# A two-layer attention kernel: projections spread one by one at the start, idling calls and bias sums moved, inverse sums by transposes

**Trace summary.** The page is one execution under the profiler, slowest core; times in us unless marked ns, Lnnn a source line. Parts: engine busy times, 40 slices in busy tenths (PEclk is TensorE's granted clock), DMA queues, the critical chain, the costliest instruction groups (busy, mean ns, idle before and its releaser), DMA issues.

```text
span 593.2 us, 9384 instructions; the slowest of 8 cores (589.9 to 593.2 us)
## 1 busy us (share of the span) xinstructions
PE 543.7 (92%) x3296; PEld 478.6 (81%) x3296; DVE 462.5 (78%) x744; ACT 396.0 (67%) x615; POOL 372.5 (63%) x206
## 2 busy tenths in 40 slices
PE   0677997999999999999999999999988799999994
PEld 0556886889999999999999999999977597988973
DVE  4645689999989889989989988998954075677658
ACT  4423667767877877887787787787775526556544
POOL 6430004778988888898888887898899841334110
PEclk9999999999999999999999999999998989999998
DMA  8200687899978998998887998896896500000003
GB/s 225 94 1 1 177 269 194 174 211 209 207 186 210 217 216 206 219 204 205 228 198 190 229 218 201 224 222 150 223 213 182 178 1 1 2 1 1 1 1 141
DMA packets 36207, 92.39 MB, mean 156 GB/s; under 512 B 9152, under 2 KB 10816, under 8 KB 36160
## 3 DMA queue, kind: packets, MB, share of 16 engines
q1 hardware_dynamic: 36160, 91.79, 64.3%
HBM read 16.26 MB, written 8.39 MB: 42 GB/s over the span
## 4 chain that ended last, share of the span: by engine, by line
PE 72%; DVE 9%; SPq 5%; DMA 5%; POOL 4%; ACT 2%; issue 2%; DVEq 0%; ACTq 0%
PE psA L382 8%; PE psA L386 8%; PE psO L469 8%; PE psO L458 8%; PE psA L383 8%; PE psO L460 8%; PE l_ps L1073 5%; POOL pT L366 4%; SPq L276 3%; PE l_ps L1063 3%; PE l_ps L1116 2%; DMA cells<-in_x 2%; DVE cells L783 2%; DMA pT<-cells 2%; DVE cells L773 1%
## 5 line engine op out<-in xcount | busy, mean ns | idle before, releaser
L366 POOL TENSOR_TENSOR pT<-pT,ph 128x1024 fp32r<-128x1024 f32 x104 | 249.2, 2409 | 104.0 <-ACT ph L600 103.6
L773 DVE TENSOR_SCALAR_CACHE_REDUCE cells<-psA 128x1024 f32<-128x1024 f32 x128 | 154.2, 1205 | 31.9 <-PE psA L386 25.9
L783 DVE STREAM_TRANSPOSE cells<-cells 128x1024 f32<-128x1024 f32 x128 | 158.0, 1234 | 4.0 <-ACT cells L548 4.0
L600 ACT ACTIVATE ph<-pT 128x1024 fp32r<-128x1024 f32 x104 | 110.2, 1060 | 68.2 <-PE psO L460 51.6
L548 ACT ACTIVATE cells<-cells,nm 128x1024 f32<-128x1024 f32 x128 | 145.7, 1138 | 4.7 <-DVE nm L778 4.7
L458 PE MATMUL psO<-ph,gT_h 128*128 128x256 f32 x512 | 129.1, 285 | 3.6 <-ACT ph L600 3.6
L460 PE MATMUL psO<-ph,gT_l 128*128 128x256 f32 x512 | 127.6, 281 | 0.0
L382 PE MATMUL psA<-phi_h,th 128*128 128x512 f32 x256 | 102.3, 400 | 9.7 <-DVE phi_l L740 4.7
L458 PEld LDWEIGHTS psO<-ph,gT_h 128*128 128x128 f32 x512 | 97.0, 189 | 10.0 <-ACT ph L600 5.5
L386 PE MATMUL psA<-phi_l,th 128*128 128x512 f32 x256 | 101.4, 396 | 0.0
L460 PEld LDWEIGHTS psO<-ph,gT_l 128*128 128x128 f32 x512 | 96.9, 189 | 5.0
(11 more groups left out here) (189 smaller groups left out, 802.3 us busy)
## 6 DMA issues: line engine op xcount, KB each, us to landing
pT<-cells SPq DMA_DIRECT2D x512, 128.0 KB, 3.3
cells<-in_x SPq DMA_DIRECT2D x8, 512.0 KB, 10.4
xr<-in_x SPq DMA_DIRECT2D x8, 512.0 KB, 5.5
th_d<-th_out SPq DMA_DIRECT2D x6, 512.0 KB, 3.5
th<-th_d SPq DMA_DIRECT2D x6, 512.0 KB, 5.9
x_d<-xr SPq DMA_DIRECT2D x6, 512.0 KB, 3.2
l_xs<-x_d SPq DMA_DIRECT2D x6, 512.0 KB, 9.0
out_y<-l_xs SPq DMA_DIRECT2D x3, 512.0 KB, 3.1
```

The lines of the kernel that those rows point to most:

```text
L366: ins = pool.tensor_tensor(p, p.bitcast(F32), high.bitcast(F32), ALU.subtract)
L600: ins = act.activation(self.ph[:, m % 2, :, :].rearrange("p k (a q) -> p a k q", q=QB), self.turned(u, at).bitcast(F32), ACT.Copy)
L773: ts_(self.cell(n), self.score_tile(n), 1.0, None, ALU.mult, ALU.max, accum_out=self.mx[:, r % 2, c:c + 1]).then_inc(self.evaced, 1)
L783: dve.transpose(self.cell(n), self.cell(n)).then_inc(self.flipped, 1)
```

**Old kernel.**

| what | value |
|---|---|
| measured time, median of 3 | 595.94 us (595.89 to 610.1) |
| the profiled execution's own time / its span | 594.96 us / 593.2 us |
| TensorE (PE) busy | 543.7 us, 92% |
| VectorE (DVE) busy | 462.5 us, 78% |
| ScalarE / GpSimd busy | 396.0 / 372.5 us |
| chain that ended last, share on PE | 72% |
| the 8 idling calls (16 matmul records) | 21.76 us to 23.79 us |
| bias sums (12 records), start and length | 25.19 us, 1.50 us |
| first matmul of phi 0 | 27.02 us |
| first scores of cells 0, 1, 2, 3 | 34.58, 40.55, 46.49, 52.47 us |

**Computes.**

```python
def L0(x):                                    # x: 4 x 256 x 4096 after a group norm
    s = x * sigmoid(mean * cfc0 + std * cfc1) # a gate per channel, from the image's statistics
    theta, phi, g = (w @ s + b for w, b in ...)      # 128 x 256 weights each
    attn = softmax(theta.T @ phi, axis=-1)    # 4096 x 4096
    return s + out_w @ (g @ attn.T) + out_b
def L1(x):                                    # linear attention, 8 heads of 32, then a layer norm
    ...
x = x + L0(group_norm(x))
x = x + L1(group_norm(x))
```

**Modification.** The first four projections are phi 0, theta 0, phi 1, phi 2, and the lists behind them shift so that the last projection that a cell needs is followed by another one before that cell's scores. The bias sums stand behind phi 0 and no longer ahead of it; in phi 0 the waits for the high and low weights are taken per channel tile, and in all projections the pass with the low weights comes third. Eighteen idling calls stand ahead of the gate's result in place of eight. The inverse sums are no longer split into halves and spread with four matmuls of 256 columns, but by two fp32 transposes of a broadcast column.

```diff
-        self.zid = sb("zid", [P, 3 * P], F32R)
-        self.ident = self.zid[:, P:2 * P].bitcast(F32)
+        self.ident = sb("ident", [P, P])
...
-    BEFORE = (("phi", 0), ("phi", 1), ("theta", 0))
-    BETWEEN = ((("phi", 2), ("phi", 3)), (("phi", 4), ("phi", 5)), (("phi", 6), ("phi", 7)),
-               (("theta", 1),), (("g", 0), ("g", 1)), (("theta", 2),), (("theta", 3), ("g", 2)),
+    BEFORE = (("phi", 0), ("theta", 0), ("phi", 1), ("phi", 2))
+    BETWEEN = ((("phi", 3), ("phi", 4)), (("phi", 5), ("phi", 6)), (("phi", 7), ("theta", 1)),
+               (("g", 0),), (("g", 1),), (("theta", 2),), (("theta", 3), ("g", 2)),
...
-        def project(out, w, c):
-            for k in range(KT):
+        def project(out, w, c, first=False):
+            for k in range(KT):
+                if first:
+                    pe.wait_ge(self.wh_ready, k + 1)
                 pe.matmul(out, self.w_h[:, k, w, :], self.x_h[c][:, k, :], start=(k == 0), stop=False)
-                pe.matmul(out, self.w_l[:, k, w, :], self.x_h[c][:, k, :], start=False, stop=False)
-                ins = pe.matmul(out, self.w_h[:, k, w, :], self.x_l[c][:, k, :], start=False, stop=(k == KT - 1))
+                pe.matmul(out, self.w_h[:, k, w, :], self.x_l[c][:, k, :], start=False, stop=False)
+                if first:
+                    pe.wait_ge(self.wl_ready, k + 1)
+                ins = pe.matmul(out, self.w_l[:, k, w, :], self.x_h[c][:, k, :], start=False, stop=(k == KT - 1))
             return ins
+
+        def bias_sums():
+            for w in range(3):
+                for k in range(KT):
+                    ins = pe.matmul(psA[:, 3, w:w + 1], self.w_raw[:, k, w, :], self.ab[:, 1, k:k + 1],
+                                    start=(k == 0), stop=(k == KT - 1))
+            ins.then_inc(self.bias_mm, 1)
...
         def inverse(u):
-            pe.wait_ge(self.sums, u * 4 + 4)
+            pe.wait_ge(self.sums, u * 2 + 2)
...
             for t in range(2):
-                at = sh.zid[:, (1 - t) * P:(3 - t) * P]
-                pe.matmul(psM[:, 0, 0:UNIT], self.inv_h[:, t:t + 1].to_broadcast([P, P]), at, start=(t == 0), stop=False)
-                ins = pe.matmul(psM[:, 0, 0:UNIT], self.inv_l[:, t:t + 1].to_broadcast([P, P]), at,
-                                start=False, stop=(t == 1))
+                ins = pe.transpose(psM[:, 0, t * P:(t + 1) * P], self.dsum[:, 1, t:t + 1].to_broadcast([P, P]), sh.ident[:])
             ins.then_inc(self.inv_mm, 1)
...
-        keep_clock(pe, psM[:, 0, 0:P], sh.grp[:], sh.ident[:], 8)
+        keep_clock(pe, psM[:, 0, 0:P], sh.grp[:], sh.ident[:], 18)
         pe.wait_ge(self.ab_ready, 1)
-        for w in range(3):
-            for k in range(KT):
-                ins = pe.matmul(psA[:, 3, w:w + 1], self.w_raw[:, k, w, :], self.ab[:, 1, k:k + 1],
-                                start=(k == 0), stop=(k == KT - 1))
-        ins.then_inc(self.bias_mm, 1)
-        pe.wait_ge(self.wl_ready, KT)
-
         for what, c in self.BEFORE:
             projection(what, c)
+            if (what, c) == self.BEFORE[0]:
+                bias_sums()
...
-            elif i == 1:
-                dve.wait_ge(self.sums, u * 4 + 1)
-                ins = dve.reciprocal(self.dsum[:, 1, :], self.dsum[:, 0, :])
-            elif i == 2:
-                dve.wait_ge(self.sums, u * 4 + 2)
+            else:
+                dve.wait_ge(self.sums, u * 2 + 1)
                 if u >= 1:
                     dve.wait_ge(self.inv_mm, u)
-                ins = dve.tensor_copy(self.inv_h[:], self.dsum[:, 1, :])
-            else:
-                dve.wait_ge(self.sums, u * 4 + 3)
-                ins = tt(self.inv_l[:], self.dsum[:, 1, :], self.inv_h[:].bitcast(F32), ALU.subtract)
+                ins = dve.reciprocal(self.dsum[:, 1, :], self.dsum[:, 0, :])
             ins.then_inc(self.sums, 1)
```

More of the change, by code:

```diff
@@ L136, in __init__ @@
         self.dsum = sb("dsum", [P, 2, 2])
-        self.inv_h = sb("inv_h", [P, 2], F32R)
-        self.inv_l = sb("inv_l", [P, 2], F32R)
         with ExitStack() as early:
@@ L323, in pool @@
         pool.memset(sh.omean[:], 1.0 / C).then_inc(sh.consts, 1)
-        pool.memset(sh.zid[:].bitcast(F32), 0.0).then_inc(self.const_step, 1)
+        pool.memset(sh.ident[:], 0.0).then_inc(self.const_step, 1)
         pool.memset(sh.grp[:], 1.0 / GC).then_inc(self.const_step, 1)
         pool.wait_ge(self.const_step, 2)
-        pool.affine_select(out=sh.zid[:, P:2 * P], in_=sh.ident[:], compare_op=ALU.not_equal, fill=1.0, base=0,
+        pool.affine_select(out=sh.ident[:], in_=sh.ident[:], compare_op=ALU.not_equal, fill=1.0, base=0,
                            pattern=[[-1, P]], channel_multiplier=1).then_inc(sh.consts, 1)
@@ L398, in phi @@
                 pe.wait_ge(self.phil_ready, c - 1)
-            project(psO[:, c % 2, :], 1, c).then_inc(self.phi_mm, 1)
+            project(psO[:, c % 2, :], 1, c, c == 0).then_inc(self.phi_mm, 1)
         def theta(b):
@@ L846, in dve @@
             u, at = divmod(s - self.SUMS_AT, UNIT_CELLS)
-            if 0 <= at < 4 and 0 <= u < UNITS:
+            if 0 <= at < 2 and 0 <= u < UNITS:
                 inverse_sums(u, at)
```

**Forecast.** The prediction took TensorE to bound the steady part and its waits on its own evacuations the start. About 5.5 us there, 4 us from inverse sums and VectorE's part not fully counted made 9 to 9.5 us off 595.94: 586.8 us, range 583.5 to 591.5.

**Outcome.** Faster: a run takes 1.8% less time than it did.

The changed kernel takes 585.67 us (median of 4, 585.5 to 586.21) against 595.94 us before; the ratio is 0.9823 with a 95% interval of 0.9805 to 0.9841, so it is faster by 1.8%, some 10.3 us between the medians. In some executions the cores of a die ran at a lower granted clock and took longer (two of the four of the kernel before, 609.75 and 610.1 us), and every ratio in this text leaves such executions out.

The account below looks back on a forecast made before the run.

Parts of the forecast that it names:

- the bias sums cost 1.4 us wherever they stand: Start: the bias sums were taken to cost 1.4 us both ahead of phi 0 and behind it.
- the order of the projections: Start, cells 0 to 3: one projection behind each needed one cuts TensorE's idling from 6.3 to about 2.1 us, gaining 4.2 us.
- some 0.5 us of waiting at each of four cells: Cells 0 to 3: idling left after 1.4 us of matmuls against about 2.0 us from last matmul to score.
- the steady term: Inverse sums: two transposes for four matmuls save 0.29 us per unit, about 14 units where TensorE bounds: 4 us.
- nothing added to the steady path: Steady part: the change was claimed to add no work to the path there.
- the two VectorE operations taken away near 100 us: Near 100 us, where VectorE is busy: two tiny operations fewer per unit may give 0.5 to 1 us, not counted fully.
- the half clock would be mostly gone: Start: ten matmuls in 3.5 us at half clock cost some 1.6 us, expected mostly gone.
- phi 0 would start at 26.2 us instead of 27.0 us: Start: TensorE stays busy up to phi 0, which starts near 26.2 us instead of 27.0 us.
- The eighteen calls: Ahead of phi 0: eighteen idling calls instead of eight reach from 21.8 to about 26.1 us, keeping TensorE busy.
- The strongest way to a slower kernel: Bias sums delay phi 0's evacuation, half clock lasts longer, stores and transfers at 60 to 110 us swallow the gain: near 598 us.
- Its 5.5 us for the start: Start: order, earlier phi 0 and half clock mostly gone, with bias sums at unchanged cost, together about 5.5 us.

**Why the prediction came close in the total and missed in its parts.**

The prediction was 586.8 us; 585.67 us were measured, a gain of 10.3 us instead of 9.1 us. The direction and the main cause were right. The step that failed is that the bias sums cost 1.4 us wherever they stand, so that the new prologue would be a gain. Three more terms had the wrong size, some too small and some too large, and that the total came out close is luck.

**Main cause: the order of the projections, right, and larger than forecast.** Put alone into the kernel before, the new order brought it to 590.9 us against the 595.7 us that the kernel before took on the same chip, ratio 0.9921: 4.7 us, nearly half of the gain. With the old order put back into the changed kernel alone, the first scores of cell 5, by which both orders have made the same projections, came 33.4 us after the gate was ready (the start of ScalarE's first write of the scaled weights) and not 28.1 us. TensorE's waits for the low halves ahead of cells 0 to 3 fell from 6.3 us to 0.9 us. The prediction had the mechanism but forecast 4.2 us, leaving some 0.5 us of waiting at each of four cells. It mixed two counts. The latency from the start of the last matmul to the score's start is 1.95 us, of which the row of waits shows only 1.56 us, as the record of that matmul ends 0.39 us after its start. The prediction took the remainder from the 2.0 us between starts and the idle time from the row of waits. Counted one way, the 1.95 us between starts became 0.60 us; counted the other way, the wait of 1.56 us became 0.21 us. So each of the cells gains nearly the whole of the projection put in, 1.95 - 0.60 = 1.35 us; three of them are 4.1 us and cell 0 gives the rest. By cell 5 the order alone had gained 5.6 us on the mean of the cores, and 5.4 us on those whose clock was as in the kernel before.

**The inverse sums: right as a cause, the steady term too large, the other too small.** Alone they brought the kernel before down by 0.7% (ratio 0.9932, 4.1 us), the second main part. The prediction took 0.47 us for the four matmuls and 0.18 us for two transposes, from a row of four. In place, two transposes take 0.14 us up to the next score, but that score's first matmul lasts 0.32 us until the next starts and not 0.23 us, where the prediction had nothing added to the steady path. The unit gains 0.47 - 0.14 - 0.09 = 0.24 us; two consecutive units went from 24.46 and 23.07 us to 24.24 and 22.84 us. From the first to the 14th call the changed kernel gained 2.7 us where 4 us were forecast. Against that, the two VectorE operations taken away near 100 us were worth 1.5 us once: with the inverse sums changed alone, the first inverse call came 1.85 us earlier, of which only 0.3 us stood at cell 5. One of the two, on 128 x 2 elements, took 1.86 us there, and it stood ahead of the low half of g for which TensorE waited; without it the matmuls behind that wait came 1.0 us earlier and the scores behind them another 0.35 us. The prediction named this, put it at 0.5 to 1 us, and did not count it fully.

**The prologue: wrong.** The prediction said that the half clock would be mostly gone, worth 1.6 us or nearly, and that phi 0 would start at 26.2 us instead of 27.0 us. The half clock went, 0.81 on the mean from 24 to 33 us on all cores before and 1.00 after, and its price was right: in the kernel before with the inverse sums changed alone, two cores happened to keep the full clock, and from phi 0 to cell 0 they took 5.97 us where the other six took 7.5 us. But eighteen idling calls, the bias sums behind phi 0 and the waits per channel tile, put alone into the kernel before, gave a ratio of 0.9997 (0.9984 to 1.0011). What failed is "the bias sums cost 1.4 us wherever they stand". In the kernel before they stood ahead of phi 0 and filled a wait for the scaled weights, so that they cost nothing. Behind phi 0 they take 1.25 us of TensorE in the middle of the projections: from phi 0 to cell 0 it is 7.30 us at full clock. That cancels most of what the clock gives back.

The eighteen calls failed as well. The prediction had them end near 26.1 us; they ended between 26.05 and 27.58 us, held phi 0 back on five of the eight cores, and phi 0 started at 26.7 us on the mean. With eight calls in the changed kernel phi 0 starts 0.76 us after the gate and not 1.26 us, and the clock is still full. With eighteen calls the bias sums cost 1.4 us in either place: moved ahead of phi 0 in the changed kernel, they delay it by 1.4 us, and cell 0 comes when it did. The best start on record is that of two cores of the changed kernel with the old prologue put back, which happened to keep the full clock: they reached cell 5 27.3 us after the gate, the changed kernel 28.1 us.

**What pushed the other way.** The strongest way to a slower kernel, a longer stretch at half clock with the head start swallowed between 60 and 110 us, did not come about: the first inverse call is 7.2 us earlier than before, more than the 5.9 us at cell 5. The last two units give back 0.5 us: from the 14th to the 16th inverse call it is 38.1 us and not 37.5 us. Among the variants at full clock this distance goes from 37.4 to 38.1 us; what sets it was not tried.

**The sum.** 5.9 us at cell 5, 1.3 us up to the first inverse call, 2.7 us in the steady part and -0.5 us at the end make 9.4 us on the mean of the cores. The prediction had 5.5 us, at most 1 us, 4 us and nothing. Its 5.5 us for the start held 4.2 us for the order, and so some 1.3 us for the prologue; the runs show 5.4 us for the order and 0.3 to 0.5 us for the prologue. Two terms too small and two too large met near the right total. The three parts alone give 0.79%, 0.68% and 0.03%, together 1.5%, against 1.8% measured with an interval from 1.6% to 2.0%; with the bias sums moved ahead, the changed kernel measured 1.5%. The parts add up within what the runs can tell.

**What to carry to other kernels.**

Where a consumer waits on the evacuation of the matmuls just issued, put one independent group of matmuls behind them: as long as the group is shorter than the latency between the starts, its whole length is gained (1.35 us of a group of 1.37 us here, against a latency of 1.95 us). Before moving small work off the front of a stage, see whether it fills a wait there. Price a small operation on a busy engine by its row in the stretch where the engine bounds (1.86 us here, where the median was 0.69 us), and a short matmul by the distance up to the second instruction behind it.

**What the runs showed of the hardware.**

The granted clock from 24 to 33 us fell only with the whole old prologue: eight idling calls, a wait of TensorE (1.40 us), then the one-column bias sums, then a wait again (0.33 us). In that form it was 0.81 or less in the mean on all 8 cores of the kernel before and on six of eight in each of three variants; the other two cores stayed at 1.00 with the same instructions. With the eighteen calls and the bias sums ahead it was 1.00 on all cores, and with eight calls and the bias sums behind phi 0, after 2.08 us of idling, it was 1.00 too. Both of these also have the waits per channel tile and no wait between the bias sums and phi 0; these were not put back alone, so which of the differences keeps the clock is open. From 28.5 to 32 us, behind the bias sums of the kernel before, 0.51 was granted on its slowest core, so nearly all of that stretch ran at the lower of the two levels, 1.2 GHz. The Trainium skill, in "TensorE: Matmul & The Clock Gate", Part 1, says that the slow level is TensorE's default and that activity releases it. The traces agree in this stretch: the fall came behind two waits with one-column matmuls between them, though the wait of 2.08 us alone did not bring it.

A VectorE operation with two SBUF inputs on 128 x 2 elements took from 0.155 to 2.285 us, 0.694 us in the median of 16, and the one at 100.13 us ended with GpSimd's operation. So did the others: on the slowest core of the kernel before all 16 began while a GpSimd operation ran and ended 0.02 us behind its end (one 0.07 us). The Trainium skill, in "SBUF — State Buffer", section "SBUF: two separate sides", says that a VectorE operation with two SBUF inputs and a GpSimd operation that reads SBUF take a common port pair for the whole instruction, whichever starts first, and that the other blocks; the trace agrees, with the ends at 101.99 and 101.98 us.

Behind a pair of fp32 transposes the next matmul of 512 columns took 0.32 us up to the following one and not 0.23 us, though the pair itself had taken only 0.14 us. The first projection matmul behind the one-column bias sums shows 0.32 us too (29.92 to 30.24 us), and the first score behind a wait 0.33 us (40.55 to 40.88 us), so it is open whether the transposes are the cause.

One chip ran the same program at a granted clock of 0.81 to 0.93 from 55 to 60 us on (637.84 us for the kernel before), another at full clock (595.7 us). On both, the order was worth the most, then the inverse sums, and the prologue least: put back in the changed kernel on the first chip, they took 6.6, 5.1 and 1.2 us more than that kernel with eight idling calls.
